# A five-stage model on one core: another state input and product order in the token stage, convolution weights split in halves, identity products in the last cross batch

## The chip, the core and the metric

The kernel runs on one NeuronCore of a Trainium2 chip. Its engines are TensorE (PE in the rows; its weight loads are PEld), VectorE (DVE), ScalarE (ACT), GpSimd (POOL) and SyncE (SP, which here only starts transfers). Each works through its own list of instructions in order and waits for the others by semaphores. The metric is the device time of one execution in microseconds, the median of several runs. One execution was also taken by the hardware profiler; all rows below are of it.

## What is computed

The input is 4 x 512 token numbers, batch B = 4, T = 512, width D = 256. A residual network follows, all in fp32:

```
h = token_stage(x)                                 # embedding, then 4 layers
h = h + scan_stage(norm(h))                        # selective scan
h = h + slot_stage(norm(h))                        # 16 slots, 16 experts, cross attention back to the tokens
h = h + conv_stage(norm(h))                        # grouped convolution
h = h + expert_stage(norm(h))                      # top 2 of 8 experts

one layer of the token stage:
    xp = x @ W_in.T ; x_in, x_gate = split(xp)     # 256 -> 2 x 512
    u  = silu(causal conv of 4 taps(x_in) + cb)
    Bu = u @ WB.T                                  # 512 -> 64, the state input
    hs[t] = 0.95 * hs[t-1] + 0.05 * Bu[t]          # along the tokens
    y  = (hs @ WC.T + Dv * u) * silu(x_gate)
    z  = y @ Wo.T + x
    x  = (z - mean) * rsqrt(var + 1e-5) * g + b
```

## The kernel before

The stages run one after another with a barrier between them; h stays in SBUF. Three of the five stages are touched.

**Token stage** (lines 43 to 462). The work is cut into 4 layers x 4 batches, n = 4 l + s, of 512 tokens. `pipeline` (line 91) calls one `step` per batch on every engine; within a step an engine works on three batches at once: the new batch n (turn of h, projection, convolution), the batch n-1 ("mid": state input, scan, first half of the state output) and n-2 ("old": second half of the state output, output product, statistics); "last" normalises batch n-3. Layers 1 to 3 are a hardware loop with four steps in its body. Each engine's order within the step is written by hand:

- TensorE (line 183 on): turn of h (line 194); state output of blocks 2 and 3 of n-2 (`output_of_state`); state input of n-1 (line 205, fp32, 4 products); output product of n-2 (line 219, which waits for all four gates yg); projection of n, for each of 4 blocks m a product for x_in and one for x_gate; state output of blocks 0 and 1 of n-1. Block m of the projection waits for the convolution of block m-2, whose bank it takes.
- A product of two fp32 matrices at one pass is done as three products of fp32r parts (`split_product`, line 33): each operand is split into a high part, which is its value rounded to fp32r by a copy on ScalarE, and a low part, the difference, by VectorE. W_in, xT, W_C and hs are split so; W_B and W_out are not.
- ScalarE: high parts of W_in (line 260), xT (267) and hs (250), of the experts' weights (290), and for each block the first tap (297), Silu of the gate (302) and Silu of u (283).
- VectorE: low part of xT (343), yt = u * Dv + state output (330), in the first step of a layer the low part of W_in (323, in one instruction behind yt), scan (356), xg and h of n-3 (364, 369), low part of hs (375), in the second step of a layer that of W_C (379), the residual z (388), statistics (392, 398), then three taps for each of the four blocks (408).
- GpSimd: gates yg = yt * silu(x_gate) of blocks 2 and 3 (447), variance and its power (454, 457), low part of the experts' weights for the expert stage (460), gates of blocks 0 and 1.
- SyncE's queue loads the next layer's weights and carries the experts' weights in and their two parts out.

**Slot stage** (from line 1171). Its end is the cross attention: for each batch b scores (1409), exponent (1515), division (1688), turn (1426), product (1437), residual (1695).

**Conv stage** (line 1905). It normalises h batch by batch; W_in is loaded in one transfer (1941), its high part taken in one ScalarE instruction (2054) and its low part in one VectorE instruction (2107), and TensorE begins projection 0 behind both. The grouped convolution's weights are split behind that (2065, 2125).

`keep_busy` in several stages multiplies the identity by itself where TensorE would wait.

## Time and profile before

| | us |
|---|---|
| runs: median (lowest, highest) of 3 | 1848.66 (1848.58, 1858.19) |
| profiled execution, its own time | 1855.56 |
| its span in the trace | 1853.8 |
| PE busy, share of the span | 1592.6 (86%) |
| DVE | 1168.2 (63%) |
| ACT | 815.8 (44%) |
| POOL | 695.0 (37%) |
| token stage | 0 to 475 |
| scan stage | 475 to 1027 |
| slot stage | 1027 to 1275 |
| conv stage | 1275 to 1510 |
| PE busy from 1350 to 1450 | 96.14 of 100 |
| mean granted clock of TensorE, share of 2.4 GHz | 0.937 |

The profiled execution's time is its span and some 2 us around it. In the rows, times are in us from the start of the span unless marked ns; a row of the timeline is start, duration, engine, line, operation, what is written and read, its shape and how many instructions in a row were merged, and in brackets how long the engine had been idle before and who released it. A matmul's duration has a tail that overlaps the next one's, so the time per product is read from a row of many. An fp32 product that isn't a turn leaves two records.

### The profile page before, as it was taken

The numbers are of one execution on the slowest core, as the hardware profiler recorded it, in microseconds if no ns is written. First come the engines' busy times: TensorE is split into PE (matmuls) and PEld (weight loads), VectorE is DVE, ScalarE is ACT, GpSimd is POOL, SyncE is SP. The second block draws the span as 40 slices with busy tenths as digits, with TensorE's granted clock in tenths as the row PEclk, the third lists the DMA queues.
The fourth block names the chain that finished last, engine by engine and source line by source line (L and its number), as shares of the span: only waits on it lengthen the run. The fifth ranks groups of instructions, "written<-read, shape, count | busy, mean of one in ns | idle before, by whom it ended". The sixth has DMA issues, their size and how long they took to land. (4 is left out here: it accounts for less than half of the span.)

```text
span 1853.8 us, 25820 instructions
## 1 busy us (share of the span) xinstructions
PE 1592.6 (86%) x8430; PEld 1212.9 (65%) x8430; DVE 1168.2 (63%) x2126; ACT 815.8 (44%) x1359; POOL 695.0 (37%) x574
## 2 busy tenths in 40 slices
PE   5999999997788687698788898785999887999997
PEld 3777677675566575577666653264777666888886
DVE  4788788876688998998999540054445443333343
ACT  4444444441479869669875121112222221232231
POOL 6344343444155755665776200000002223324332
PEclk9999999998988899898999998887999998999998
DMA  5433433341100000000000719903911038464221
GB/s 182 170 125 132 173 132 151 129 152 52 37 1 1 2 1 1 2 1 1 2 1 2 289 50 422 386 0 114 300 57 35 32 139 328 134 225 140 35 38 24
DMA packets 58937, 194.43 MB, mean 105 GB/s; under 512 B 9488, under 2 KB 36496, under 8 KB 41648
## 3 DMA queue, kind: packets, MB, share of 16 engines
q1 hardware_dynamic: 49024, 176.30, 25.7%
q0 software_dynamic: 9792, 16.60, 4.3%
q8 instruction: 66, 1.08, 0.3%
q14 instruction: 55, 0.45, 0.1%
HBM read 127.69 MB, written 65.18 MB: 104 GB/s over the span
## 5 line engine op out<-in xcount | busy, mean ns | idle before, releaser
L987 DVE TENSOR_TENSOR_SCAN s_hs<-s_dA,bank 128x512 f32<-128x512 f32 x256 | 302.1, 1207 | 17.6 <-PE bank L677 6.8
L666 PE MATMUL bank<-ident,s_w 128*128 128x128 f32 x1024 | 173.6, 297 | 50.3 <-DVE s_hs L987 36.4
L677 PE MATMUL bank<-ident,s_hs 128*128 128x128 f32 x1024 | 172.4, 296 | 45.3 <-DVE s_hs L987 27.6
L1117 POOL TENSOR_TENSOR s_w<-s_dtxT,s_bc 128x512 f32<-128x512 f32 x128 | 133.0, 1040 | 155.0 <-PE bank L666 151.5
L677 PEld LDWEIGHTS bank<-ident,s_hs 128*128 128x128 f32 x1024 | 131.4, 153 | 78.0 <-DVE s_hs L987 42.3
L825 ACT ACTIVATE s_dA<-s_dt,s_neg_a 128x512 f32<-128x512 f32 x256 | 172.9, 712 | 8.6 <-DVE s_hs L987 8.6
L666 PEld LDWEIGHTS bank<-ident,s_w 128*128 128x128 f32 x1024 | 128.4, 153 | 73.0 <-DVE s_hs L987 43.6
L39 PE MATMUL bank<-s_w,s_xT 128*128 x702 | 171.5, 389 | 2.6 <-DVE s_hh L2424 1.3
L39 PE MATMUL bank<-xT,w_in_high 128*128 128x512 f32 x512 | 165.8, 399 | 2.9 <-DVE xT L343 2.0
L1126 POOL TENSOR_TENSOR s_y<-s_y,s_part 128x512 f32<-128x512 f32 x118 | 151.8, 1287 | 30.1 <-ACT s_part L837 29.7
L408 DVE SCALAR_TENSOR_TENSOR acc<-bank,taps,acc 128x511 f32<-128x511 f32 (+2 forms) x192 | 143.2, 746 | 26.6 <-ACT acc L297 22.0
L39 PEld LDWEIGHTS bank<-s_w,s_xT 128*128 128x128 f32 x702 | 125.9, 190 | 26.3 <-issue 5.2
L219 PE MATMUL bank<-w_out,yg 128*128 128x256 f32 x512 | 118.5, 391 | 20.0 <-POOL yg L447 19.8
L219 PEld LDWEIGHTS bank<-w_out,yg 128*128 128x128 f32 x512 | 98.6, 195 | 47.2 <-issue 22.3
L447 POOL TENSOR_TENSOR yg<-yt,sg 128x512 f32<-128x512 f32 x64 | 87.3, 1385 | 87.1 <-DVE yt L330 60.3
L39 PEld LDWEIGHTS bank<-xT,w_in_high 128*128 128x128 f32 x512 | 97.3, 190 | 25.5 <-DVE xT L343 2.4
L39 PE MATMUL bank<-s_w,s_hT 128*128 (+1 forms) x702 | 101.2, 293 | 1.9 <-DVE s_hT L2440 1.9
L39 PE MATMUL bank<-xT,w_in_low 128*128 128x512 f32 x256 | 100.7, 393 | 0.0
L2474 POOL DMA_INDIRECT out_h<-s_yt,s_xt x39 | 61.9, 1587 | 90.3 <-DVE s_yt L2429 86.7
L844 ACT ACTIVATE s_w<-s_dtxT,s_bc 128x512 f32<-128x512 f32 x128 | 91.5, 716 | 8.3 <-PE bank L666 8.1
L2360 ACT ACTIVATE s_hT<-bank 128x512 fp32r<-128x512 f32 x39 | 23.3, 598 | 163.0 <-PE bank L2312 163.0
L1016 DVE SCALAR_TENSOR_TENSOR s_y<-bank,s_bc,s_y 128x512 f32<-128x512 f32 x122 | 88.9, 729 | 8.6 <-PE bank L677 8.2
(364 smaller groups left out, 3027.0 us busy)
## 6 DMA issues: line engine op xcount, KB each, us to landing
s_w<-expert_parts SPq DMA_DIRECT2D x16, 2176.0 KB, 11.7
s_W<-in_s_W SPq DMA_DIRECT2D x32, 1024.0 KB, 16.1
expert_rows<-s_pad SPq DMA_DIRECT2D x8, 2193.0 KB, 23.0
expert_low<-in_s_w SPq DMA_DIRECT2D x16, 1088.0 KB, 5.0
expert_parts<-expert_high SPq DMA_DIRECT2D x16, 1088.0 KB, 4.0
expert_parts<-expert_low SPq DMA_DIRECT2D x16, 1088.0 KB, 4.0
s_Wg<-in_s_Wg SPq DMA_DIRECT2D x16, 1024.0 KB, 18.4
w_in<-in_W_inT SPq DMA_DIRECT2D x4, 1024.0 KB, 7.4
```

Source lines behind the costliest of these rows:

```text
L39: mm = pe.matmul(out, a, b, start=(start and i == 0), stop=(stop and i == len(terms) - 1))
L219: mm = pe.matmul(bank[PT[j]][:, t * D:(t + 1) * D], yg[:, s % 2, k, (2 * j + t) * P:(2 * j + t + 1) * P], w_out[:, k, :], start=(k == 0), ...
L408: dve.scalar_tensor_tensor(acc[:, m % 2, j:T], pb[:, 0:T - j], taps[:, 4 * m + 3 - j:4 * m + 4 - j], acc[:, m % 2, j:T], ALU.mult, ALU.add ...
L447: pool.tensor_tensor(yg[:, s % 2, m, :], yt[:, m % 2, :], sg[:, s % 2, m, :], ALU.mult).then_inc(yg_ready, 1)
L666: mm = pe.transpose(input_bank(g, c)[:, t * P:(t + 1) * P], w[:, g % 2, t, c * P:(c + 1) * P], ident[:, :])
L677: mm = pe.transpose(state_bank(g, t)[:, c * P:(c + 1) * P], hs[:, g % 2, c, t * P:(t + 1) * P], ident[:, :])
L825: act.activation(dA[:, (g * MI + c) % AHEAD, :], dt[:, b % 2, c, :], ACT.Exp, scale=neg_a[:, c, g % S:g % S + 1]).then_inc(dA_ready, 1)
L844: act.activation(w[:, g % 2, t, :], dtxT[:, b % 2, t, :], ACT.Copy, scale=bc[:, b % 2, t, g % S:g % S + 1]).then_inc(w_act, 1)
L987: dve.tensor_tensor_scan(hs[:, g % 2, c, :], dA[:, (g * MI + c) % AHEAD, :], input_bank(g, c)[:, :], 0.0, ALU.mult, ALU.add).then_inc(hs_r ...
L1016: dve.scalar_tensor_tensor(y[:, b % 2, t, :], state, factor, y[:, b % 2, t, :], ALU.mult, ALU.add).then_inc(y_added, 1)
L1117: pool.tensor_tensor(w[:, g % 2, t, :], dtxT[:, b % 2, t, :], bc[:, b % 2, t, g % S:g % S + 1].broadcast_to([P, INNER]), ALU.mult).then_in ...
L1126: pool.tensor_tensor(y[:, b % 2, t, :], y[:, b % 2, t, :], part[:, t // 2, :], ALU.add).then_inc(part_added, 1)
```

## The change

- State input: ScalarE computes Silu of each block a second time, rounded to fp32r (`u_parts[0]`), GpSimd takes the low part (`low_u`). W_B is split too, and its parts lie side by side as 128 columns. Three products of the high part of u with both parts of W_B, four of the low part with W_B's high part, and one more of the first kind: 8 one-pass products, whose 128 rows are scanned; W_C is loaded twice, to 128 rows, so that the state output adds the two halves. W_C's scaling by 0.05 is merged into its split.
- TensorE does block 0 of the projection before the output product, and blocks 1 to 3 after it; VectorE does convolution 0 before the residual.
- W_in's parts are made in halves (blocks 0 and 1, then 2 and 3). In the loop's first step of a layer the first half comes ahead of xT's parts, the second's low part ahead of convolution 0.
- GpSimd takes the low part of the experts' weights between the last gates and the variance, and waits for `x_ready` first. xg is written over z.
- Slot stage: in the last cross batch 34 identity products stand ahead of the turn.
- Conv stage: 14 identity products at its start; W_in's transfer and split in halves, the first table load ahead, VectorE's clearing of the edge behind the first normalisation.

```diff
@@ token stage, SyncE
-            sp.dma_start(w_c[:, :], a["W_CT"][0]).then_inc(w_c_loaded, 16)
+            for i in range(2):
+                sp.dma_start(w_c[i * N:(i + 1) * N, :], a["W_CT"][0]).then_inc(w_c_loaded, 16)
...
+        half_of = lambda w, i: w[:, :, :].rearrange("p k (g c) -> p (k g) c", g=2)[:, :, i * 2 * P:(i + 1) * 2 * P]
@@ TensorE
-                    at(pe, u_ready, MI * n)
+                    at(pe, u_low, MI * n - 1)
                     at(pe, hs_ready, n - 1)
                     if s == 1:
-                        pe.wait_ge(w_b_loaded, l * 16 + 16)
+                        at(pe, w_b_split, l * 2 + 2)
+                    for k in range(MI - 1):
+                        pe.matmul(bank[PB][:, :], w_b_parts[:, k, :], u_parts[:, 0, k, :], start=(k == 0), stop=False)
                     for k in range(MI):
-                        mm = pe.matmul(bank[PB][0:N, :], w_b[:, k, :], u[:, (s + 1) % 2, k, :], start=(k == 0), stop=(k == MI - 1))
-                    mm.then_inc(bu_psum, 1)
+                        if k == MI - 1:
+                            at(pe, u_low, MI * n)
+                        pe.matmul(bank[PB][0:N, :], w_b_parts[:, k, 0:N], u_parts[:, 1, k, :], start=False, stop=False)
+                    pe.matmul(bank[PB][:, :], w_b_parts[:, MI - 1, :], u_parts[:, 0, MI - 1, :], start=False, stop=True).then_inc(bu_psum, 1)
+
+                def project(m):
...
+                if new:
+                    at(pe, xT_ready, n + 1)
+                    if s == 0:
+                        at(pe, w_in_low_set, l * 2 + 1)
+                    project(0)
                 if old:
 
                     at(pe, yg_ready, MI * (n - 1))
...
                 if new:
...
+                    for m in range(1, MI):
+                        if s == 0 and m == 2:
+                            at(pe, w_in_low_set, l * 2 + 2)
+                        project(m)
@@ ScalarE
-                    act.activation(w_in_high[:, :, :], w_in[:, :, :], ACT.Copy).then_inc(w_in_split, 1)
...
+                    act.activation(half_of(w_in_high, i), half_of(w_in, i), ACT.Copy).then_inc(w_in_high_set, 1)
+
+                if s == 0:
+                    high_w_in(0)
+                    if isinstance(l, int):
+                        high_w_in(1)
...
                     act.activation(xT[:, s % 2, 0, k, :], bank[PT[k]][:, :], ACT.Copy).then_inc(xT_high, 1)
...
+                if s == 0 and not isinstance(l, int):
+                    high_w_in(1)
...
                     act.activation(u[:, s % 2, m, :], acc[:, m % 2, :], ACT.Silu).then_inc(u_ready, 1)
+                    if m == 0:
+
+                        at(act, bu_psum, n)
+                    act.activation(u_parts[:, 0, m, :], acc[:, m % 2, :], ACT.Silu).then_inc(u_high, 1)
 
                 if mid:
                     state_high()
+                if s == 0:
+
+                    act.wait_ge(w_b_loaded, l * 16 + 16)
+                    at(act, bu_psum, n)
+                    act.activation(w_b_parts[:, :, 0:N], w_b[:, :, :], ACT.Copy).then_inc(w_b_split, 1)
@@ VectorE
                 if new:
-                    if s == 0:
-                        at(dve, p_conv, n * MI)
-                        dve.tensor_copy(taps[:, :], of_layer(l, slice(0, 5 * MI))).then_inc(taps_set, 1)
+                    if not isinstance(l, int) and s == 0:
+                        low_w_in(l, 0)
 
                     for k in range(KD):
                         at(dve, xT_high, n * KD + k + 1)
...
                 if new and s == 1:
 
                     at(dve, w_c_split, l * 2 + 1)
-                    dve.tensor_tensor(w_c_low[:, :], w_c5[:, :], w_c_high[:, :], ALU.subtract).then_inc(w_c_split, 1)
+                    dve.scalar_tensor_tensor(w_c_low[:, :], w_c[:, :], INP, w_c_high[:, :], ALU.mult, ALU.subtract).then_inc(w_c_split, 1)
...
+                if new:
+                    if s == 0:
+                        if not isinstance(l, int):
+                            low_w_in(l, 1)
+                        at(dve, taps_set, l + 1)
+                    convolve(0)
                 if old:
...
                 if new:
...
+                    if s == 0 and not isinstance(l, int):
+                        low_w_b(l)
+                    for m in range(1, MI):
+                        convolve(m)
@@ GpSimd
+            def low_u(n, s, ms):
+
+                for m in ms:
+                    at(pool, u_high, n * MI + m + 1)
+                    at(pool, u_ready, n * MI + m + 1)
+                    at(pool, bu_psum, n)
+                    pool.tensor_tensor(u_parts[:, 1, m, :], u[:, s % 2, m, :], u_parts[:, 0, m, :], ALU.subtract).then_inc(u_low, 1)
+
             def step(l, s, n, new, mid, old, last):
                 if old:
                     gate(n - 2, s, (2, 3))
+                if mid:
+                    if last:
+                        at(pool, x_ready, n - 2)
+                    at(pool, e_high, n)
+                    pool.tensor_tensor(split[:, (s + 1) % 2, :].bitcast(F32R), split[:, (s + 1) % 2, :], high[:, (s + 1) % 2, :], ALU.subtract).then_inc(e_low, 1)
+                if old:
                     at(pool, var, n - 1)
...
+                if new:
+                    low_u(n, s, (0, 1, 2))
                 if mid:
-                    at(pool, e_high, n)
...
                     at(pool, o_psum, 2 * n - 4)
-                    gate(n - 1, s + 1, (0, 1))
+                    gate(n - 1, s + 1, (0,))
+                if new:
+                    low_u(n, s, (3,))
+                if mid:
+                    gate(n - 1, s + 1, (1,))
@@ slot stage, TensorE
+                if b == B - 1:
+                    pe.wait_ge(cd_ready, 2 * B - 2)
+                    for _ in range(34):
+                        pe.matmul(bank[0][:, 0:P], ident[:, :], ident[:, :], start=True, stop=True)
                 turn_cross(b)
@@ conv stage
+            for i in range(2):
+                sp.dma_start(half_of(w_in[:, :, :], i), half_of(a["s4_in"], i)).then_inc(in_loaded[i], 16)
...
+            for _ in range(14):
+                pe.matmul(bank[7][:, 0:P], ident[:, :], ident[:, :], start=True, stop=True)
             nm.pe_turn(pe, 0)
-            pe.wait_ge(w_split, 1)
...
+                    if b == 0 and m % 2 == 0:
+                        pe.wait_ge(w_split, m // 2 + 1)
...
+            act.preload_act_table(ACT.Silu)
+            high_in(0)
...
             turned(0)
+            high_in(1)
             act.wait_ge(cv_loaded, 32)
...
+            nm.dve_stats(dve, 0)
+            nm.dve_apply(dve, 0)
             dve.memset(edge[:, :, :], 0.0).then_inc(edge_set, 1)
...
+            low_in(0)
...
             turned_low(0)
+            low_in(1)
             projected_low(0, (0, 1))
```

## Rows read from the trace of the kernel before

**Rows 1.** Busy time by stretch, a plain batch: PE, PEld, DVE, ACT, POOL, PEclk, DMA

```profile
188.50:214.70 26.20, 25.93 (x111) 19.00 (x110) 20.98 (x40) 11.40 (x17) 11.14 (x7) 1.00 0.44 173
```

**Rows 2.** Groups of the token stage (0 to 480): count | busy us, mean ns | idle before

```profile
L205 PE MATMUL bank<-u,w_b 128*64 128x512 f32 x128 | 59.9, 612 | 1.6 <-ACT u L283 1.6
...
L283 ACT ACTIVATE u<-acc 128x512 f32<-128x512 f32 x64 | 40.0, 625 | 11.1 <-DVE acc L408 11.1
...
L351 DVE COPY d_vec<-par 128x4 f32 x3 | 1.8, 592 | 0.4
```

**Rows 3.** Timeline of TensorE, one plain batch

```profile
188.15 1.09 PE L194 MATMUL bank<-ident,h 128*128 128x128 f32 x8
...
194.68 7.17 PE L219 MATMUL bank<-w_out,yg 128*128 128x256 f32 x32 [0.28 <-POOL yg L447]
...
214.28 1.09 PE L194 MATMUL bank<-ident,h 128*128 128x128 f32 x8
```

**Rows 4.** Timeline of VectorE, the same batch

```profile
194.44 1.21 DVE L356 TENSOR_TENSOR_SCAN hs<-decay,bank 64x512 f32<-64x512 f32 x1 [1.84 <-PE bank L205]
195.58 1.64 DVE L364 SCALAR_TENSOR_TENSOR xg<-z,mv,ln_g 128x256 f32<-128x256 f32 x4
197.25 1.67 DVE L369 SCALAR_TENSOR_TENSOR h<-xg,rstd,ln_b 128x256 f32<-128x256 f32 x4
198.84 0.68 DVE L375 TENSOR_TENSOR hs_parts<-hs,hs_parts 64x512 fp32r<-64x512 f32 x1
...
201.88 0.69 DVE L388 TENSOR_TENSOR z<-bank,h 128x512 f32<-128x512 f32 x1 [1.77 <-PE bank L219]
...
204.35 2.29 DVE L408 SCALAR_TENSOR_TENSOR acc<-bank,taps,acc 128x511 f32<-128x511 f32 x3
```

**Rows 5.** First batches of layers 2 and 3: one line's durations (min/median/max), then timeline

```profile
L323 DVE TENSOR_TENSOR w_in_low<-w_in,w_in_high x4: 2293/2930/2945, 11.9 to 327.9; 128x2048 fp32r<-128x2048 f32 x4
...
218.56 4.56 POOL L447 TENSOR_TENSOR yg<-yt,sg 128x512 f32<-128x512 f32 x2 [0.71 <-DVE yt L330]
219.05 2.94 DVE L323 TENSOR_TENSOR w_in_low<-w_in,w_in_high 128x2048 fp32r<-128x2048 f32 x1
...
223.25 8.86 PE L219 MATMUL bank<-w_out,yg 128*128 128x256 f32 x32 [2.72 <-POOL yg L447]
...
323.11 1.09 PE L194 MATMUL bank<-ident,h 128*128 128x128 f32 x8
...
351.66 1.09 PE L194 MATMUL bank<-ident,h 128*128 128x128 f32 x8
```

**Rows 6.** Timeline of VectorE at the end of the token stage

```profile
457.02 2.94 DVE L364 SCALAR_TENSOR_TENSOR xg<-z,mv,ln_g 128x256 f32<-128x256 f32 x4
```

**Rows 7.** Timeline of GpSimd and TensorE there

```profile
449.02 4.78 POOL L460 TENSOR_TENSOR expert_low<-expert_low,expert_high 128x2176 fp32r<-128x2176 f32 x1
453.76 5.12 POOL L447 TENSOR_TENSOR yg<-yt,sg 128x512 f32<-128x512 f32 x4
...
458.94 9.31 PE L219 MATMUL bank<-w_out,yg 128*128 128x256 f32 x32 [8.69 <-POOL yg L447]
```

**Rows 8.** Timeline of TensorE, 20 identity products of the slot stage

```profile
1046.33 4.63 PE L1261 MATMUL bank<-ident 128*128 128x128 f32 x40
```

**Rows 9.** Timeline of TensorE, the last two cross batches

```profile
1253.84 3.72 PE L1437 MATMUL bank<-s_Wg 128*128 128x256 f32 x16 [0.74 <-ACT s_Wg L1526]
...
1264.02 1.97 PE L1426 MATMUL bank<-ident,s_Wg 128*128 128x128 f32 x8 [4.74 <-DVE s_Wg L1688]
...
1266.67 6.46 PE L1437 MATMUL bank<-s_Wg 128*128 128x256 f32 x16 [0.69 <-ACT s_Wg L1526]
```

**Rows 10.** Timeline of TensorE, projections 0 and 1 of the conv stage

```profile
1287.67 13.53 PE L39 MATMUL bank<-s_xT,s_w_in 128*128 128x512 f32 x48 [5.55 <-issue]
...
1312.66 1.04 PE L516 MATMUL bank<-ident,s4n_xn 128*128 128x128 f32 x8
...
1316.25 11.22 PE L39 MATMUL bank<-s_xT,s_w_in 128*128 128x512 f32 x48 [0.61 <-DVE s_xT L2113]
```

More of the change, by code:

```diff
@@ L319, in _, with low_w_in, low_w_b @@
             dve.wait_ge(par_loaded, 16)
-            def split_w_in(l):
-                at(dve, w_in_split, l * 2 + 1)
-                dve.tensor_tensor(w_in_low[:, :, :], w_in[:, :, :], w_in_high[:, :, :], ALU.subtract).then_inc(w_in_split, 1)
+            def low_w_in(l, i):
+                at(dve, w_in_high_set, l * 2 + i + 1)
+                dve.tensor_tensor(half_of(w_in_low, i), half_of(w_in, i), half_of(w_in_high, i), ALU.subtract).then_inc(w_in_low_set, 1)
+            def low_w_b(l):
+                at(dve, w_b_split, l * 2 + 1)
+                dve.tensor_tensor(w_b_parts[:, :, N:2 * N], w_b[:, :, :], w_b_parts[:, :, 0:N], ALU.subtract).then_inc(w_b_split, 1)
             def gate_input(n, s, ms):
@@ L344, in step @@
                     i.then_inc(xT_ready, 1)
+                    if s == 0:
+                        at(dve, p_conv, n * MI)
+                        dve.tensor_copy(taps[:, :], of_layer(l, slice(0, 5 * MI))).then_inc(taps_set, 1)
+                        if isinstance(l, int):
+                            low_w_b(l)
                 if old:
                     gate_input(n - 2, s, (2, 3))
-                if not isinstance(l, int) and new and s == 0:
-                    split_w_in(l)
                 if new and s == 1:
@@ L378, in step, with convolve @@
                     at(dve, w_c_split, l * 2 + 1)
-                    dve.tensor_tensor(w_c_low[:, :], w_c5[:, :], w_c_high[:, :], ALU.subtract).then_inc(w_c_split, 1)
+                    dve.scalar_tensor_tensor(w_c_low[:, :], w_c[:, :], INP, w_c_high[:, :], ALU.mult, ALU.subtract).then_inc(w_c_split, 1)
+                def convolve(m):
+                    for j, before, done in ((1, p_tap, p_conv1), (2, p_conv1, p_conv2), (3, p_conv2, p_conv)):
+                        at(dve, before, n * MI + m + 1)
+                        dve.scalar_tensor_tensor(acc[:, m % 2, j:T], bank[PP[m % 2]][:, 0:T - j], taps[:, 4 * m + 3 - j:4 * m + 4 - j],
+                                                 acc[:, m % 2, j:T], ALU.mult, ALU.add).then_inc(done, 1)
+                if new:
+                    if s == 0:
+                        if not isinstance(l, int):
+                            low_w_in(l, 1)
+                        at(dve, taps_set, l + 1)
+                    convolve(0)
                 if old:
@@ L400, in step @@
                 if new:
-                    if s == 0:
-                        at(dve, taps_set, l + 1)
-                    for m in range(MI):
-                        pb = bank[PP[m % 2]]
-                        for j, before, done in ((1, p_tap, p_conv1), (2, p_conv1, p_conv2), (3, p_conv2, p_conv)):
-                            at(dve, before, n * MI + m + 1)
-                            dve.scalar_tensor_tensor(acc[:, m % 2, j:T], pb[:, 0:T - j], taps[:, 4 * m + 3 - j:4 * m + 4 - j],
-                                                     acc[:, m % 2, j:T], ALU.mult, ALU.add).then_inc(done, 1)
+                    if s == 0 and not isinstance(l, int):
+                        low_w_b(l)
+                    for m in range(1, MI):
+                        convolve(m)
                 if mid:
@@ L1929, in conv_stage @@
         pad_set, rows_cleared = sem("pad_set"), sem("rows_cleared")
-        loaded, in_loaded, cv_loaded, zeroed = sem("loaded"), sem("in_loaded"), sem("cv_loaded"), sem("zeroed")
+        loaded, cv_loaded, zeroed, in_loaded = sem("loaded"), sem("cv_loaded"), sem("zeroed"), [sem(f"in_loaded{i}") for i in range(2)]
+        half_of = lambda w, i: w.rearrange("p k (g c) -> p (k g) c", g=2)[:, :, i * 2 * P:(i + 1) * 2 * P]
         p_psum, g_psum, sg_ready, cv_psum, r_ready = (sem(n) for n in ("p_psum", "g_psum", "sg_ready", "cv_psum", "r_ready"))
@@ L1940, in _ @@
                   rnT_psum, rnT_ready, f_psum, f_ready, cp_psum, r2_ready, o_psum, h_ready)
-            sp.dma_start(w_in[:, :, :], a["s4_in"]).then_inc(in_loaded, 16)
+            for i in range(2):
+                sp.dma_start(half_of(w_in[:, :, :], i), half_of(a["s4_in"], i)).then_inc(in_loaded[i], 16)
             sp.wait_ge(zeroed, 1)
@@ L2052, in _, with high_in @@
         def _(act):
[L2053 to L2054 removed]
+            def high_in(i):
+                act.wait_ge(in_loaded[i], 16)
+                act.activation(half_of(w_in2[:, 0, :, :], i), half_of(w_in[:, :, :], i), ACT.Copy).then_inc(w_high, 1)
+            act.preload_act_table(ACT.Silu)
+            high_in(0)
             def turned(b):
@@ L2099, in _, with low_in @@
         def _(dve):
+            def low_in(i):
+                dve.wait_ge(w_high, i + 1)
+                dve.tensor_tensor(half_of(w_in2[:, 1, :, :], i), half_of(w_in[:, :, :], i), half_of(w_in2[:, 0, :, :], i), ALU.subtract).then_inc(w_split, 1)
+            nm.dve_stats(dve, 0)
+            nm.dve_apply(dve, 0)
             dve.memset(edge[:, :, :], 0.0).then_inc(edge_set, 1)
```

85 lines of the change are left out of this document (34 added, 51 removed).

## The prediction

> **What bounds the kernel now.** I read the busy time of each engine by stretch first, then the groups of instructions, then the order in time within one batch. In a plain batch of the token stage TensorE works 25.9 of 26.2 us and VectorE 21.0 [rows 1]; so TensorE's chain is the bound, with VectorE close behind. A batch runs from one turn of h to the next, 188.15 to 214.28, 26.1 us [rows 3]; the first batch of a layer takes 28.6 (323.11 to 351.66) [rows 5]. The reader is to see two things in these rows: TensorE's only wait is for the gates of GpSimd (0.28 us, 2.7 in the first batch of a layer), and GpSimd and VectorE sometimes stretch each other's instructions.
>
> **State input.** The fp32 product takes 59.9 / 16 = 3.7 us per batch [rows 2]. It becomes 8 one-pass products of 512 columns; 48 of that form take 11.2 us, 0.23 each [rows 10], so 1.85: 1.9 less on the bounding engine. Added: on ScalarE one more Silu per block, 0.62 [rows 2]; on GpSimd one 128x512 subtraction per block. No row shows that subtraction; the nearest is the gate of the same shape, 5.12 / 4 = 1.28 [rows 7], and the dearest a gate stretched by a VectorE instruction, 4.56 - 1.28 = 3.3 [rows 5]. I take 1.28, since shape and operands agree.
>
> **Reordered products.** Block 0 of the projection (12 products, 2.7 us) goes ahead of the output product and covers the wait for the gates. What is late next: GpSimd now has, behind the last high parts, subtraction 2, gate 0, subtraction 3, gates 1, 2 and 3, six times 1.28 = 7.7 us, and the high part of block 2 is there some 2 us after the projection's end (two evictions and two Silus of 0.6): 9.7. TensorE has from that end a state output (6 products and gaps, 1.7), then turn and second state output, 194.68 - 188.15 - 0.28 - 3.7 = 2.6 [rows 3], state input 1.85 and block 0, 2.7: 8.9. So it still waits 0.8. A plain batch becomes 26.1 - 0.3 - 1.9 + 0.8 = 24.7, -1.4. There are seven of these (batch 3, and batches 2 and 3 of three layers): **-10**.
>
> **The expert subtraction.** It moves ahead of the variance and waits for the normalised h instead. It takes 4.78 us [rows 7]. Beside the convolution it disturbed nothing, but VectorE's instructions with both inputs in SBUF are another matter. When xg met a gate, its four instructions took 2.94 us instead of 1.64 [rows 4, 6]; the difference, 1.30, is a whole gate, and the gates took their usual 5.12 / 4 [rows 7], so the gate got in between two xg instructions. The other way round the split of w_in took 2.94 us where it takes 2.29 alone, and two gates 4.56 instead of 2.56 [rows 5]: here VectorE got in between two gates. Whoever was waiting went next.
>
> Now the new order. VectorE does scan 1.2, xg 1.64, h 1.67, then the low part of hs, 0.68 [rows 4]. h releases GpSimd while hs already runs, so the expert subtraction gets in behind hs. In a plain batch VectorE's next work reads PSUM, and nothing is lost. In batch 0 of a layer the next is the second half of the w_in split, in batch 1 the low part of w_c; both read SBUF twice, and by these rows both wait 4.8 us. Behind them stand convolution 0 (2.3), two adds (1.4), statistics (1.8) and convolution 1 (2.3) [rows 4], for which TensorE's block 3 waits; then block 3 (2.7), state output and a gap (1.9): 12.4 us to the next turn.
> Batch 1: the last yt ends 6.2 us after the turn (GpSimd's chain: 9.7 less two gates and the 1.7 ahead of the turn, and yt itself), d_vec's copy and the scan 1.8 [rows 2, 4], xg and h 3.3, hs 0.6, the wait 4.8, w_c 0.65: 17.3; with 12.4 it is 29.7 against 26.1, +3.6. Batch 0: half the split (1.15) ahead of xT, and ScalarE's half, put hs's end at 13.5; then 4.8, the other half 1.15, w_b's low part 0.35 and 12.4: 32.2 against 28.6, +3.6. Blocks 1 and 2 would cover the wait, but TensorE is through block 1 at 19.1. Six such batches: **+21.6**.
>
> **Other token terms.** Batches 1 and 2: -0.5 together (1.9 saved in each, but here the expert subtraction waits for no h and catches hs itself). The clock fell once (output product 8.86 instead of 7.2 [rows 5]) behind a wait of 2.7; two other such waits left it alone. That -1.7 goes, and gaps of 2.8 and 3.1 us in six batches bring some back, partly under VectorE's lateness: +3. End of the stage: the expert subtraction stands ahead of the last four gates, and TensorE waits 8.69 us [rows 7]; now it runs beside the output product: -4.6, up to 2.1 more if the next product (9.31) finds the higher clock: **-5**. The second w_c transfer, w_b's parts, z in place, w_c's missing copy and three more semaphores: under TensorE's work in plain batches, a few tenths at most; what of them lies on VectorE in batches 0 and 1 is counted there. Token stage: -10 + 21.6 - 0.5 - 1.7 + 3 - 5 = **+7.4**.
>
> **Cross batch.** The last turn waits 4.74 us, from 1259.28 to 1264.02, and it and its product take 1.97 and 6.46 at the lower clock; a batch earlier the product took 3.72 [rows 9]. 34 identity products at 4.63 / 20 less the tail, 0.22 each [rows 8], take 7.6 us: the turn starts at 1266.9, 2.9 later, and turn, copy and product then need 3.7 less. **-0.8**; at 1.2 GHz the 34 would cost 7.6 more, but TensorE has just worked at 2.4.
>
> **Convolution's start.** Projection 0 starts at 1287.67, behind the whole split of w_in, and takes 13.53 instead of 11.22 [rows 10]. With halves the split is done before xT is. 14 identity products at 0.22 to 0.44 end near 1281.2, and from a turn to its projection batch 1 needs 3.6 with a wait of 0.6 [rows 10], so it starts near 1284.4: -3.3, and -2.2 by the clock; ScalarE's part of the w_cv split now holds the first block, +0.5. **-5** (bounds 0, if the clock falls again and the halves land late, and -6.5). The stage is TensorE's to its last batch, so this stays.
>
> **Sum.** 7.4 - 0.8 - 5 = +1.6 against the profiled execution's 1855.6 us. That one was 6.9 above the median of the runs shown, 1848.7; I carry the difference over: **1850.3 us**.
>
> **A rule against the trace.** The row of the w_in split (2.29 to 2.94) could be read as two engines sharing a rate; then the six batches would lose little, as in the first rival. The Trainium skill, "SBUF — State Buffer", section "Who interferes with whom", states that a VectorE instruction with two SBUF inputs and a GpSimd instruction that reads SBUF exclude each other for the whole instruction, in order of issue. By that rule, which the trace bears out for instructions of 1.3 us and no row shows for 4.8, the sum is the forecast's 1850; by shared rates it would be 1818.
>
> **Rivals.**
> 1. *VectorE isn't held.* It gets in first with its next instruction, or shares. Batches 0 and 1 of a layer then take 27.2 and 25.0, -1.4 and -1.1, three of each: -7.5 instead of +21.6, and no new gaps (-3): **1818**. For it: instructions without a gap between them might be favoured. Against: in rows 6 the second xg instruction lost to the waiting gate.
> 2. *Slower: the expert subtraction gets in ahead of hs.* That is so if VectorE asks for hs more than about 0.1 us (the lag of a gate behind its yt) after the last h. Then each of the seven plain batches takes h's end 10.4 + 4.8 + 0.7 + 12.4 = 28.3 instead of 24.7, +25: **1876**. Against: hs starts as h ends (197.25 + 1.67 and 198.84 [rows 4]).
> 3. *The clock.* TensorE falls to 1.2 GHz at both gaps of the six batches and once more in the convolution's start: +10 to +13: **1862**.
>
> **Chances.** Forecast 0.50 (its own range 1840 to 1860: batches 0 and 1 are good to 1.5 us each, six of them), rival 1 0.28, rival 2 0.08, rival 3 0.14. About 0.5%, 9.2 us, is what a measurement can tell from no change. Faster by more (below 1839.4): rival 1 and a part of the forecast, 0.37; within: 0.41; slower: rivals 2 and 3, 0.22. The range takes in rival 1 with the bounds of its terms, and rival 3: 1813 to 1866.
>
> **What would show it.** 1.85 us of state input per batch: first step right. Plain batches of 24.7: second. Instructions of some 5 us for w_c's low part and the second half of the w_in split, and TensorE idle before blocks 2 and 3 there: third; 0.7 and 1.15 mean rival 1, and hs at 5 us rival 2. In the drain a wait of 4 instead of 8.7; projection 0 three us earlier in 11.2. The forecast is wrong if a layer takes under 105 or over 115 us, where I expect 111.

## The result, and the profile after

The changed kernel takes **1832.26 us** (median of 4 runs, 1825.78 to 1832.65) against 1849.47 for the kernel before in the same measurement: ratio 0.9881, 95% interval 0.9849 to 0.9912. The forecast was 1850.3, no difference; the time lies in its range, 18 us below the forecast and 14 above the 1818 of the first rival. The profiled execution took 1832.65 us, its span 1830.8, which is 23.0 less than before. By stages (a stage is counted from where its first instructions start on TensorE or VectorE behind the barrier; before at 475.4, 1028.0, 1275.1 and 1511.9):

| | before | after | difference |
|---|---|---|---|
| token stage | 475.43 | 456.21 | -19.2 |
| scan stage (not touched) | 552.6 | 549.0 | -3.6 |
| slot stage | 247.0 | 248.9 | +1.9 |
| conv stage | 236.8 | 234.4 | -2.5 |
| expert stage (not touched) | 341.8 | 342.3 | +0.4 |

The scan stage and the slot stage up to its last cross batch run the same instructions as before; their -3.6 and +2.4 lie within the spread between executions: in the fourteen traces of this case the scan stage takes 548.6 to 553.7, and the slot stage with 34 products 242.8 to 248.9.

TensorE's timeline in a plain batch after the change, which answers to [rows 3]:

```profile
186.67 1.03 PE L198 MATMUL bank<-ident,h 128*128 128x128 f32 x8
189.83 0.84 PE L209 MATMUL bank<-u_parts,w_b_parts 128*128 128x512 f32 x3
190.51 1.09 PE L213 MATMUL bank<-u_parts,w_b_parts 128*64 128x512 f32 x4
191.44 0.39 PE L214 MATMUL bank<-u_parts,w_b_parts 128*128 128x512 f32 x1
194.83 7.17 PE L241 MATMUL bank<-w_out,yg 128*128 128x256 f32 x32 [0.28 <-POOL yg L485]
211.41 1.04 PE L198 MATMUL bank<-ident,h 128*128 128x128 f32 x8
```

The state input runs from 189.83 to 191.67, 1.84 us as forecast, and a turn follows its predecessor after 24.74 us. In the trace TensorE waits 0.64 us for yt behind the turn, and 0.28 for the gates. From turn to turn the batches take, before and after, in us: batch 0 to 1 17.4 and 17.8, **1 to 2 20.5 and 25.2**, 2 to 3 26.0 and 25.2; the first batches of layers 1 to 3 28.6, 30.3, 28.6 and 27.0 each time; their second batches 26.1 and 24.75; the others 26.2 and 24.8. From the last turn to the stage's end it is 71.4 and 66.8.

Now the place on which the forecast hung, the second batch of layer 1. VectorE's timeline, then GpSimd's, which answer to [rows 4]:

```profile
148.33 0.69 DVE L404 TENSOR_TENSOR hs_parts<-hs,hs_parts 128x512 fp32r<-128x512 f32 x1
148.93 0.69 DVE L408 SCALAR_TENSOR_TENSOR w_c_low<-w_c,w_c_high 128x512 fp32r<-128x512 f32 x1
149.54 2.31 DVE L413 SCALAR_TENSOR_TENSOR acc<-bank,taps,acc 128x511 f32<-128x511 f32 x3
```

```profile
148.58 5.77 POOL L502 TENSOR_TENSOR expert_low<-expert_low,expert_high 128x2176 fp32r<-128x2176 f32 x1 [3.34 <-DVE h L398]
```

The reader is to see who is long: an instruction's record, its line in the trace, includes the time that it waits for the other engine's access to SBUF. Alone the experts' subtraction takes 4.8; here it has 5.77, and w_c's low part has its 0.69. The subtraction began its record 0.35 us ahead of w_c's low part and still let it pass. In the first batch it is 6.29, beside 1.22 for the second half of the w_in split, by VectorE's timeline and GpSimd's:

```profile
113.22 2.28 DVE L346 TENSOR_TENSOR w_in_low<-w_in,w_in_high 128x1024 fp32r<-128x1024 f32 x1 [0.85 <-ACT w_in_high L274]
...
123.17 0.69 DVE L404 TENSOR_TENSOR hs_parts<-hs,hs_parts 128x512 fp32r<-128x512 f32 x1
123.77 1.22 DVE L346 TENSOR_TENSOR w_in_low<-w_in,w_in_high 128x1024 fp32r<-128x1024 f32 x1
```

```profile
123.41 6.29 POOL L502 TENSOR_TENSOR expert_low<-expert_low,expert_high 128x2176 fp32r<-128x2176 f32 x1 [3.34 <-DVE h L398]
```

The experts' subtraction held nothing on VectorE in these six batches. Shorter GpSimd instructions did: the first half of the w_in split takes 2.28 instead of 1.22 in each first batch, where a subtraction of u runs when it starts, and behind it TensorE waits 1.7 us for xT.

VectorE was held elsewhere, in batch 1, where no h is normalised and the subtraction doesn't wait for VectorE; VectorE's timeline and GpSimd's:

```profile
40.11 4.52 DVE L380 COPY d_vec<-par 128x4 f32<-128x4 f32 x1
44.54 1.21 DVE L385 TENSOR_TENSOR_SCAN hs<-decay,bank 128x512 f32<-128x512 f32 x1
```

```profile
39.73 4.87 POOL L502 TENSOR_TENSOR expert_low<-expert_low,expert_high 128x2176 fp32r<-128x2176 f32 x1
```

A copy of four elements per partition takes 4.52 us, because the subtraction had started 0.38 us ahead of it. The scan, hs and convolution 0 stand behind it, and the batch takes 4.7 us more than before. In batch 2 hs's low part is held in the same way, 5.16 us. The drain (the end of the token stage), by TensorE's timeline, answers to [rows 7] (there 8.69 of waiting):

```profile
422.25 8.86 PE L241 MATMUL bank<-w_out,yg 128*128 128x256 f32 x32 [2.91 <-POOL yg L485]
...
440.23 8.79 PE L241 MATMUL bank<-w_out,yg 128*128 128x256 f32 x32 [4.20 <-POOL yg L485]
```

The last cross batch (to [rows 9]) and the conv stage's start (to [rows 10]), TensorE's timeline:

```profile
1238.71 7.75 PE L1504 MATMUL bank<-ident 128*128 128x128 f32 x68
1246.30 1.04 PE L1482 MATMUL bank<-ident,s_Wg 128*128 128x128 f32 x8
1248.07 3.72 PE L1493 MATMUL bank<-s_Wg 128*128 128x256 f32 x16 [0.74 <-ACT s_Wg L1586]
...
1258.88 1.09 PE L572 MATMUL bank<-ident,s4n_xn 128*128 128x128 f32 x8 [1.39 <-DVE s4n_xn L564]
1263.85 13.87 PE L39 MATMUL bank<-s_xT,s_w_in 128*128 128x512 f32 x48 [3.87 <-DVE s_xT L2186]
```

In the cross batch the division ends at 1243.56 and the turn starts 2.7 later, but turn and product are short. In the conv stage the normalisation's turn is short now, yet projection 0 still takes 13.87: the granted clock is 1.00 in the turn, 0.86 in the wait of 3.87 behind it and 0.50 in the first 3 us of the projection. ScalarE's timeline shows what that wait is for:

```profile
1260.28 1.06 ACT L2120 ACTIVATE s_w_in<-s_w_in 128x1024 fp32r<-128x1024 f32 x1 [4.90 <-DMA s_w_in<-in_s_in]
1261.24 1.07 ACT L2129 ACTIVATE s_xT<-bank 128x512 fp32r<-128x512 f32 x2
```

The first half of W_in lands 6.1 us into the stage, and its high part stands ahead of xT's.

### The profile page after: what moved, and what is told of

Same layout as the page of the kernel before. It is cut to its first block and busy times, and to the rows that moved or that the text cites. A ratio compares the mean times of both kernels' runs of the same rounds, so it can differ in the third digit from the quotient of the medians.

```text
span 1830.8 us, 26279 instructions
## 1 busy us (share of the span) xinstructions
PE 1567.3 (86%) x8526; PEld 1225.9 (67%) x8526; DVE 1180.9 (65%) x2135; ACT 843.0 (46%) x1428; POOL 781.5 (43%) x638
## 5 line engine op out<-in xcount | busy, mean ns | idle before, releaser
L39 PE MATMUL bank<-xT,w_in_high 128*128 128x512 f32 x512 | 171.2, 405 | 12.4 <-DVE xT L369 7.1
L493 POOL TENSOR_TENSOR u_parts<-u,u_parts 128x512 fp32r<-128x512 f32 x64 | 82.5, 1290 | 61.4 <-ACT u_parts L301 61.4
L502 POOL TENSOR_TENSOR expert_low<-expert_low,expert_high 128x2176 fp32r<-128x2176 f32 x16 | 86.6, 5412 | 47.1 <-DVE h L398 47.1
L39 PE MATMUL bank<-s_w,s_hT 128*128 (+1 forms) x702 | 101.3, 293 | 1.9 <-DVE s_hT L2514 1.9
```

What stands on the lines that cost most here:

```text
L39: mm = pe.matmul(out, a, b, start=(start and i == 0), stop=(stop and i == len(terms) - 1))
L493: pool.tensor_tensor(u_parts[:, 1, m, :], u[:, s % 2, m, :], u_parts[:, 0, m, :], ALU.subtract).then_inc(u_low, 1)
L502: pool.tensor_tensor(split[:, (s + 1) % 2, :].bitcast(F32R), split[:, (s + 1) % 2, :], high[:, (s + 1) % 2, :], ALU.subtract).then_inc(e_l ...
```

## The experiments

All edits are to the changed kernel unless said otherwise. The time of the kernel before differs from chip to chip (1850.3 in the first and third group, 1858.0 in the second), so ratios are against it on the same chip, and stages are compared by the traces.

**e1: who gets the port, by the time of release.** "Port" is short for the access to SBUF for which the two engines wait for each other in the rows above.

```diff
+                        if t == 2:
+                            i.then_inc(h_third, 1)        # VectorE, in the loop over h
...
-                        at(pool, x_ready, n - 2)
+                        at(pool, h_third, n - 2)
```

> The experts' subtraction on GpSimd (4.83 us) is released by the third of the four h instructions, not the fourth: 0.41 us earlier, while the order of VectorE's work is as in the changed kernel. Theory 1 (port granted in the order of requests, and the subtraction asks for it some 0.3 to 0.5 us after its record starts, so it came too late in the changed kernel): it is now waiting when hs's low part ends and gets in ahead of the next. w_c's low part takes about 5.4 us instead of 0.69 and the second w_in half about 6 instead of 1.22, three times each; batches 0 and 1 of a layer rise from 27.0 and 24.75 to about 32 and 29.5, a layer from 101.3 to 111, the kernel from 1832 to about 1860. Theory 2 (VectorE keeps the port as long as its next instruction stands ready): w_c's low part stays 0.69, the second half 1.22, the subtraction takes 6.2 and 6.7 from its earlier start, a layer stays at 101.3, 1832. Theory 3 (it now catches hs's low part itself): hs takes 5 us in every batch from n = 3 on, layer 115 or more.

Measured: 1830.47 us (one run), layers of 101.3 and 102.1. The subtraction starts its record ahead of hs now:

```profile
147.86 0.68 DVE L406 TENSOR_TENSOR hs_parts<-hs,hs_parts 128x512 fp32r<-128x512 f32 x1
148.47 0.68 DVE L410 SCALAR_TENSOR_TENSOR w_c_low<-w_c,w_c_high 128x512 fp32r<-128x512 f32 x1
```

```profile
147.71 6.15 POOL L504 TENSOR_TENSOR expert_low<-expert_low,expert_high 128x2176 fp32r<-128x2176 f32 x1 [2.94 <-DVE h L398]
```

It lets both pass. Theory 1 had it ask for the port 0.3 to 0.5 us after its record starts; now the record starts 0.76 us ahead of w_c's low part, so theory 1 is out and theory 2 stands.

**e2: more work back to back.** In the second batch of layers 1 to 3:

```diff
                     dve.scalar_tensor_tensor(w_c_low[:, :], w_c[:, :], INP, w_c_high[:, :], ALU.mult, ALU.subtract)...
+                    for i in range(2):
+                        dve.scalar_tensor_tensor(z[...], w_c[:, :], INP, w_c_high[:, :], ALU.mult, ALU.subtract).then_inc(twice, 1)
```

> In the second batch of layers 1 to 3 VectorE does two more subtractions of w_c's shape (0.6 us each, results unused) back to back behind w_c's low part. The experts' subtraction still starts its record 0.35 us ahead of w_c's low part. Theory 1 (order of requests, late request): it gets in behind w_c's low part, so one of the two added ones takes about 5.4 us, the experts' subtraction 5.8 as before, and these three batches rise from 24.75 to 29 or 30, +13 to +15 in all. Theory 2 (VectorE keeps the port while it has work ready): all three take 0.6 to 0.7, the experts' subtraction rises from 5.77 to 7.0, and the batches rise by at most 1.2, +0 to +4 in all.

Measured: 1827.93 us (one run). VectorE's timeline, then GpSimd's:

```profile
149.21 0.68 DVE L408 SCALAR_TENSOR_TENSOR w_c_low<-w_c,w_c_high 128x512 fp32r<-128x512 f32 x1
149.81 1.29 DVE L412 SCALAR_TENSOR_TENSOR z<-w_c,w_c_high 128x512 f32<-128x512 f32 x2
```

```profile
148.85 7.00 POOL L509 TENSOR_TENSOR expert_low<-expert_low,expert_high 128x2176 fp32r<-128x2176 f32 x1 [3.34 <-DVE h L398]
```

w_c's low part and both added ones pass ahead of a subtraction that waits for 2.2 us; it takes 7.00, the number that theory 2 had named. The batches grow by 0.7.

**e3: the subtraction behind hs's low part in batches 1 and 2.**

```diff
                     if last:
                         at(pool, x_ready, n - 2)
+                    else:
+                        at(pool, hs_ready, n)
```

> In batches 1 and 2, where no h is normalised, the experts' subtraction waits for hs's low part. Theory (the port: d_vec's copy of 4.52 us and hs's low part of 5.16 us were VectorE waiting for that subtraction): both fall to 0.2 and 0.7, batch 1's turn to turn from 25.2 to about 20, batch 2's by 0 to 1, kernel -5 to -6, 1827. Rival (the late output of batch 1 is due to the new state input, the GpSimd subtractions of u ahead of it): the copy falls but the period stays above 24, kernel within 1 us of 1832.

Measured: 1821.50 us (4 runs), ratio 0.9834 (0.9799 to 0.9869). The copy takes 0.16, batch 1 19.5, batch 2 24.8; the token stage ends at 449.80 instead of 456.21. VectorE's timeline:

```profile
39.32 0.16 DVE L380 COPY d_vec<-par 128x4 f32<-128x4 f32 x1
```

The theory holds in the token stage. The kernel is 5.5 below its 1827; in the profile 4.6 of that lies in the slot stage, which this edit doesn't touch.

**e4: the subtraction in its old place,** behind the variance's power, without a wait for h.

> The experts' subtraction goes back behind the variance's power, without a wait for h; all else as changed. Theory (its move is worth only the drain, and costs nothing in the layers because VectorE isn't held): layers stay at 101.3 within 0.5, the wait for the gates in the drain rises from 4.2 to about 8.7, batch 2 gains up to 4.5 (hs no longer held), batch 1 keeps its 4.5 us copy: 1832 to 1837. Rival (the move does cost something in batches 0 and 1, hidden in their 27.0 and 24.75): layers fall below 100, kernel under 1830.

Measured: 1856.67 us (10 runs), ratio 1.0022 (1.0000 to 1.0044). Both theories missed; only the drain's wait, 8.9 us, and batch 2's hs, no longer held, came as expected. The token stage takes 480.46, 24.2 more than with the subtraction moved: 26.1 to 27.0 in every plain and second batch, 27.5 to 28.2 in the first ones, 74.8 from the last turn to the end. GpSimd's timeline in one plain batch shows why; TensorE's below it:

```profile
185.41 4.92 POOL L507 TENSOR_TENSOR expert_low<-expert_low,expert_high 128x2176 fp32r<-128x2176 f32 x1
190.28 3.79 POOL L493 TENSOR_TENSOR u_parts<-u,u_parts 128x512 fp32r<-128x512 f32 x3
```

```profile
196.61 0.45 PE L213 MATMUL bank<-u_parts,w_b_parts 128*64 128x512 f32 x1 [0.83 <-POOL u_parts L493]
...
200.38 7.17 PE L241 MATMUL bank<-w_out,yg 128*128 128x256 f32 x32 [0.35 <-POOL yg L485]
```

The subtractions of u queue behind it (3.79 for three, back to back), and state input, yt and gates come late. The move isn't an extra of the change: it is what makes room on GpSimd for u's low parts. Without it the changed kernel isn't faster than the one before.

**e5: release by xg,** so that the subtraction waits while h is computed.

```diff
-                        at(pool, x_ready, n - 2)
+                        at(pool, xg_ready, n - 2)
```

> The experts' subtraction is released by xg (x_ready replaced by xg_ready in its wait): its record starts some 1.7 us earlier, so that it stands waiting while VectorE works through the four h instructions, whose second scalar is read through a pointer (rstd). The run with the third h as release left the layers at 101.3 us. Theory 1 (VectorE keeps the port while its next instruction stands ready, whatever its form): h x4 stays at 1.67, hs at 0.69, the subtraction's record grows to 7.0 and more, a layer stays at 101.3 to 102, 1832. Theory 2 (an instruction with a scalar pointer leaves the port free for a moment ahead of it, as when a gate got in between two xg instructions, rows 6): it gets in between two h instructions, h x4 takes 6.4 to 6.6, hs stays at 0.69, every batch from n = 3 on grows by 3 to 4 us, a layer to 114 to 118, 1870 to 1885.

Measured: 1886.17 us (one run), layers of 119.5 to 119.7. VectorE's timeline and GpSimd's:

```profile
215.25 6.29 DVE L398 SCALAR_TENSOR_TENSOR h<-z,rstd,ln_b 128x256 f32<-128x256 f32 x4
221.47 0.68 DVE L404 TENSOR_TENSOR hs_parts<-hs,hs_parts 128x512 fp32r<-128x512 f32 x1
```

```profile
215.68 4.79 POOL L502 TENSOR_TENSOR expert_low<-expert_low,expert_high 128x2176 fp32r<-128x2176 f32 x1 [1.93 <-DVE z L393]
```

It gets in behind the first h, and the second takes 5.1 us. This is theory 2's picture, its layers a little longer than expected: VectorE doesn't keep the port in every form.

**e6: the form alone.** As e2, with the scalar of the two added instructions read through a pointer:

```diff
-                            dve.scalar_tensor_tensor(z[...], w_c[:, :], INP, w_c_high[:, :], ...
+                            dve.scalar_tensor_tensor(z[...], w_c[:, :], d_vec[:, i:i + 1], w_c_high[:, :], ...
```

> As the run with three subtractions (two more of w_c's shape in batch 1 of layers 1 to 3), but the two added ones take their scalar through a pointer (d_vec) instead of the constant. Theory 1 (VectorE keeps the port whatever the form): as there, 0.6 to 0.7 each, the experts' subtraction 7.0, batches 25.5. Theory 2 (the pointer leaves the port free): the first added one takes about 5.4 us, the experts' subtraction 5.8, the three batches 29 to 30, +13 to +15 against that run's 1828.

Measured: the three batches take 31.8, 30.2 and 31.8 us instead of e2's 25.5, the token stage 17.5 more; 1854.71 us (one run, on the slower chip). Some 2 us of each batch are above what theory 2 had; the granted clock was 0.95 in the first of them and 0.79 in its last 8 us.

```profile
148.04 0.69 DVE L408 SCALAR_TENSOR_TENSOR w_c_low<-w_c,w_c_high 128x512 fp32r<-128x512 f32 x1
148.64 5.98 DVE L412 SCALAR_TENSOR_TENSOR z<-w_c,d_vec,w_c_high 128x512 f32<-128x512 f32 x2
```

```profile
147.68 5.74 POOL L509 TENSOR_TENSOR expert_low<-expert_low,expert_high 128x2176 fp32r<-128x2176 f32 x1 [3.34 <-DVE h L398]
```

Only the operand differs from e2: with the constant it is 0.65 each, with the pointer 5.32 for the first. This decides for theory 2 of e5 and e6.

**e7: the fp32 state input back** (on e3; no second Silu, no subtractions of u), and no identity products in the slot stage.

```diff
+                        mm = pe.matmul(bank[PB][:, :], w_b_parts[:, k, :], u[:, (s + 1) % 2, k, :], start=(k == 0), stop=(k == MI - 1))
...
-                    act.activation(u_parts[:, 0, m, :], acc[:, m % 2, :], ACT.Silu).then_inc(u_high, 1)
...
-                    low_u(n, s, (0, 1, 2))
```

> On top of the version in which the experts' subtraction waits for hs's low part in batches 1 and 2 (1821.5): the state input is an fp32 product again (W_B beside zeros, so that the rest stays as it is), ScalarE's second Silu and GpSimd's subtractions of u are gone; and the slot stage has no identity products. Theory (the state input is worth its 1.85 us on TensorE): turn to turn from 24.75 to 26.3 to 26.6 in plain batches, 101.3 to 107 or 108 for a layer, token stage +22 to +27; slot stage within 1 of before, its last turn starting with the division's end; kernel 1843 to 1850. Rival (the time came from the other order and the experts' subtraction, TensorE's new products only displace each other): plain batches stay under 25.5, kernel under 1835.

Measured: 1821.81 us (5 runs), ratio 0.9803 (0.9787 to 0.9819). The theory misses, and both signs of the rival come true, the batches just under its 25.5. TensorE's timeline:

```profile
182.68 0.50 PE L39 MATMUL bank<-hs_parts,w_c_high 128*128 128x512 f32 x1 [0.28 <-DVE yt L349]
184.18 3.60 PE L209 MATMUL bank<-u,w_b_parts 128*128 128x512 f32 x8
```

The product is 1.6 us longer than the one-pass products, and a batch takes 25.43, but every batch does, the first of a layer too. A layer is 101.8 against 101.35, the token stage 450.1 against 449.8. Without the subtractions of u TensorE's waits of a plain batch shrink from 0.9 to 0.3, and in a layer's first batch the wait of 1.7 for xT is gone. In the slot stage, from the division's end to the conv stage it is 11.3 us, before 11.1, with 34 products 10.2 to 10.6.

**e8: block 0 behind the output product again,** and convolution 0 behind the statistics (on e3); 22 identity products.

```diff
-                    project(0)
...
-                    for m in range(1, MI):
+                    for m in range(MI):
```

> Also on top of that version: block 0 of the projection goes back behind the output product and convolution 0 behind the statistics; the slot stage has 22 identity products instead of 34. Theory (block 0 covers the gates' chain on GpSimd): TensorE's wait for the gates rises from 0.3 to about 3.0 us in a plain batch, 24.75 becomes 27.4, a layer 101.3 becomes 111 to 113, token stage +35 to +42, kernel 1855 to 1863. Rival (the gates come earlier too, since ScalarE and GpSimd have slack): wait under 1 us, plain batches under 25.5, kernel within 10 of 1821.5. In the slot stage 22 products should end with the division: the last turn starts within 0.3 us of it instead of 2.7 later, -2.5 there; if the clock falls without the longer work, turn and product take 1.97 and 6.46 instead of 1.04 and 3.72, and it is +1.

Measured: 1870.06 us (5 runs), ratio 1.0079 (1.0053 to 1.0106). TensorE's timeline in a layer's last batch:

```profile
324.02 7.17 PE L236 MATMUL bank<-w_out,yg 128*128 128x256 f32 x32 [2.91 <-POOL yg L482]
```

The wait for the gates is 2.9 us there, as expected, and 4.8 in a layer's first batch. Batches take 27.4 at full clock (granted clock 1.00) and 29 where it fell behind the wait (0.94), the token stage 501.9. That is 52 more than in e3, where 35 to 42 were expected; the clock is what the theory left out. 22 identity products end with the division; turn and product are as short as with 34, and from the division's end it is 7.5 us instead of 10.2 to 10.6.

**e9: combined version.** e3, 22 identity products, and in the conv stage

```diff
             nm.pe_turn(pe, 0)
+            for _ in range(16):
+                pe.matmul(bank[7][:, 0:P], ident[:, :], ident[:, :], start=True, stop=True)
```

> Three edits on the changed kernel, each read in its own stage: the experts' subtraction waits for hs's low part in batches 1 and 2 (5.7 us in the token stage in the run of that edit alone); 22 identity products instead of 34 in the last cross batch (from the division's end to the conv stage 7.5 us instead of 10.2 to 10.6); and 16 further identity products in the conv stage between the first turn and projection 0, where TensorE waits 3.9 us. Theory (projection 0 takes 13.87 instead of 11.22 because the clock falls in that wait, as its first products at 0.43 instead of 0.23 us show): projection 0 takes 11.3 to 11.6, convolution 0 starts 2.3 to 2.6 us earlier relative to the stage. Rival (projection 0 is long because it waits for ScalarE, held by w_cv's late transfer): it stays above 13. Sum by the theory: 1832 - 5.7 - 2.9 - 2.4 = 1821.

Measured: **1818.06 us** (6 runs, 1813.05 to 1824.82), ratio 0.9820 (0.9792 to 0.9847). TensorE's timeline in the conv stage, then ScalarE's:

```profile
1252.45 4.37 PE L39 MATMUL bank<-s_xT,s_w_in 128*128 128x512 f32 x18
1258.86 7.09 PE L39 MATMUL bank<-s_xT,s_w_in 128*128 128x512 f32 x30 [2.04 <-ACT s_sg L2148]
```

```profile
1255.93 1.91 ACT L2139 ACTIVATE s_w_cv<-s_w_cv 128x2048 fp32r<-128x2048 f32 x1 [2.04 <-DMA s_w_cv<-in_s_cv]
```

The first products run at full clock, 0.23 each, and then TensorE waits 2.04 for ScalarE, which waits for w_cv and then splits it. Both causes are there, one behind the other, so that the theory gets its full clock but not its time: projection 0 still takes 13.5, and convolution 0 starts 22.9 us into the stage instead of 23.8, 0.9 earlier where 2.3 to 2.6 were expected.

**e10: the first half of W_in split a batch ahead** (on e9).

> On top of the combined version: the first half of the next layer's W_in is split in the last batch of a layer, once its blocks 0 and 1 are through (high part behind u of block 0, low part ahead of convolution 3; behind the last layer it splits a copy that nobody uses). Theory (the first batch of a layer takes 27.0 instead of 24.75 because the half's low part, 2.3 us with GpSimd's interference, stands ahead of xT's on VectorE): TensorE's wait for xT of 1.7 us goes, the batch falls to 25 or 26, the last batch of a layer grows by at most 1, token stage -1 to -5. Rival (the work only moves, and u of block 3 and the gates come later): the sum of the two batches stays at 51.8 or grows.

Measured: 1820.16 us (4 runs), ratio 0.9835 (0.9804 to 0.9866). The wait for xT is gone (5.0 us in three batches), the waits for yt rose from 7.3 to 13.4, the first batches take 27.7, 27.7 and 27.0. The rival holds; nothing is gained.

**e11: the conv stage as before** (on e3, 22 identity products).

> The token stage with the experts' subtraction behind hs in batches 1 and 2, 22 identity products in the slot stage, and the whole conv stage as it was before the change. In its place in the changed kernel the start of convolution 0, relative to the stage's start, was 23.8 us against 26.4 before. Theory (the change of the conv stage is worth these 2.5 us and no more): convolution 0 at 26.4 again, the kernel 2 to 3 us above the same version with the changed conv stage, so 4.5 to 5.5 above the combined version. Rival (the conv stage's gain is in the clock further on): more than 6 above.

Measured: 1822.87 us (4 runs), ratio 0.9849 (0.9820 to 0.9879), 4.8 above e9. Convolution 0 starts 25.5 us into the stage (before 26.4, changed kernel 23.8, e9 22.9). The medians agree with the theory, but their intervals overlap, and convolution 0 came 0.9 earlier than its 26.4.

**e12: e9 with the fp32 state input.**

> The combined version with the fp32 state input instead of the one-pass products, on the same chip. In the run of e7 every batch took 25.43 us, the first of a layer too, against 24.75 and 27.0 with the one-pass products, 101.8 against 101.35 for a layer. Theory (what TensorE saves by the one-pass products, 1.6 us, goes back into waits for yt and, in a layer's first batch, for xT): the two versions differ by less than 3 us, 0.2%. Rival (the saving is real, and another chip hid it): the combined version with one-pass products is faster by 8 us or more.

Measured: 1820.51 us (5 runs), ratio 0.9826 (0.9800 to 0.9852); batches of 25.4 to 25.5, the token stage 450.53 against 450.84. The theory holds: no difference that can be measured. In layers 1 to 3 TensorE's waits for yt, xT and the gates add up to 3 us here and to 15 in e9.

## Why the prediction was wrong

- **The failed step: "so the expert subtraction gets in behind hs ... both wait 4.8 us", +21.6.** It stood on the sentence "whoever was waiting went next", read from a gate that got in between two xg instructions [rows 4, 6]. Those instructions read a scalar through a pointer. hs's low part, the w_in split and w_c's low part don't, and between such instructions VectorE kept the port, up to 2.2 us against a waiting GpSimd (e1, e2). With a pointer in the same place (e6), and between two h instructions (e5), it lost it. The six batches took 27.0 and 24.75, where the first rival had 27.2 and 25.0, 10.5 less than before in all.
- **Batches 1 and 2: "-0.5 together", measured +4.0.** The step said that the subtraction would catch hs there, and its -0.5 leaves 3.3 us for that without a working. hs was caught in batch 2 (5.16 us), and e3 gets 0.4 back there; what the step missed is d_vec's copy in batch 1, with which the batch grew by 4.75 and without which it falls by 5.7 (e3).
- **What the subtraction's move is for.** It was booked as a cost and a shorter drain. e4 shows the other side: left in place it holds up u's low parts, +24. The chain of 9.7 us on GpSimd was worked out for the new order only; the same sum with 4.8 more in it would have pointed there.
- **State input: 1.85 was right, -1.9 was not its worth.** The plain batch of 24.7 was right (24.71 to 24.85), in part by luck: the 0.8 of waiting was worked out for the gates, and is 0.28 for them and 0.64 for yt. But with the fp32 product it would be 25.4: the rest of the change gives 0.7 of the 1.4, and in a layer's first batch the new form costs 1.5. Over the stage it is worth nothing that can be measured (e7, e12): what TensorE saves it waits. That the waits come from the subtractions of u on GpSimd and the second Silu on ScalarE is the likely reading; the runs took the two out together.
- **The clock, +3:** none came: the granted clock is 1.00 from 107 to 412 us, as the lateness of VectorE that should have brought it down didn't come. **Drain, -5:** -4.6, a wait of 4.2 as worked out.
- **Cross batch, -0.8:** -0.5 from the division's end to the stage's (11.1 to 10.6), as 2.7 of delay and 3.2 back, where 2.9 and 3.7 were forecast. With 22 products it would have been -3.6 (e8).
- **Conv start, -5:** -2.5 (convolution 0 at 26.4 and 23.8 us of the stage). Projection 0 came 2.9 earlier and not 3.3, and the -2.2 of the clock failed: the 14 products end before the turn, the clock falls in the 3.9 us behind it. "With halves the split is done before xT is" didn't hold either, as the first half lands late: from the turn to the projection it is 5.0 us and not 3.0. Where that is mended, ScalarE's wait for w_cv takes 2.0 (e9); it had been priced at 0.5.
- **Sum of the token stage.** -8.3 in six plain batches, -10.5 in the six of the failed step, +4.0 in batches 1 and 2, +0.5 in batch 0, -0.3 ahead of the first turn, -4.6 behind the last: -19.2, where the forecast had +7.4. The 26.6 between them are 30.4 of the failed step (from +21.6, with the -1.7 of the clock in one of its batches, to -10.5) and 3 of clock that wasn't lost, less 4.5 in batches 1 and 2, 1.7 in the plain batches (the seventh lies behind the last turn) and 0.6 in small terms. Of the 6.9 us that the sum carried over between a profiled execution and the median, the changed kernel shows 0.4.

The Trainium skill, "SBUF — State Buffer", section "Who interferes with whom", was cited for the forecast. Its exclusive lock for the whole instruction holds here: beside the experts' subtraction VectorE's instructions either waited it out (4.5 to 5.3 us) or weren't held at all, and a copy, which it names among those that can contend, took 4.52 us. Its sentence "Issue order, not op shape, decides who blocks" holds for d_vec's copy (0.38 us behind) and not between VectorE's instructions: in e2 a GpSimd instruction that began 0.35 us ahead of the first was served behind the third, and in e6 the form decided. Here the measurement decides.

## What to carry to other kernels

Before a long GpSimd instruction is placed beside VectorE's SBUF work, look not only at the kind of the neighbours but at whether they stand back to back with constant scalars; a gap, or a scalar read through a pointer, lets it in for its whole length, and a copy of four elements then waits as long as a large instruction. Ask of a moved instruction what would stand behind it if it stayed. And weigh a faster form by the batch without it, not by its own saving: 1.6 us saved on the bounding engine came back as waits.

## What the runs showed of the hardware

- Between VectorE instructions with two SBUF inputs and constant scalars or none, back to back, a waiting GpSimd instruction of 4.8 us wasn't let in (record of 7.00 us beside three such, e2); ahead of one with a pointer scalar it was (5.32 in e6, 5.1 in e5). Why the pointer makes the difference stays open; the trace shows only records.
- 22 identity products of 0.22 us in a wait of 4.7 us kept the granted clock up as well as 34 (1.00 in e8): turn and product 1.1 and 3.72 us instead of 1.97 and 6.46 [rows 9].
